# First feed-forward of a two-layer decoder: where the rounded halves, the third comparison and one ternary chunk stand in the engines' programs

## The edit

`BESIDE`: the pieces 14 and 15 get one ternary chunk each where they had two and none. `down_pieces`: ScalarE rounds the down weights of piece 8 together with those of piece 9, behind the silu of piece 9. ScalarE rounds the second unit (`h_hi(1)`) behind that and ahead of the chunks of piece 9, where it did so ahead of the silu of piece 10; it takes the third unit's absolute values ahead of piece 11's chunks, and rounds that unit ahead of piece 12's silu, where it did so ahead of piece 14's; the weights' rounding now comes ahead of the chunks' scaling throughout; the last two chunks are scaled together behind the silu of piece 14. On DVE the lower half of the second unit follows the product of piece 9 (before: of piece 10), the third unit's comparison follows the product of piece 11, ahead of its chunks (before: behind them), and that unit's ranks, selection and lower half all come ahead of the product of piece 12 (before: around those of pieces 12 to 14). One chunk follows the last product.

```diff
@@ -957,11 +957,15 @@
             return g.wgu[:, v - C0 + 2, y].rearrange("p (j t) -> p j t", j=M)
 
 
-        BESIDE = (0, 0, 2, 2) + (0, 0, 0, 0) + (3, 3, 3, 3) + (3, 3, 2, 0)
+        BESIDE = (0, 0, 2, 2) + (0, 0, 0, 0) + (3, 3, 3, 3) + (3, 3, 1, 1)
 
         def chunks(n):
 
             return range(sum(BESIDE[:n]), sum(BESIDE[:n + 1])) if n >= 0 else ()
+
+        def down_pieces(n):
+
+            return () if n == 2 * M else (n - 1, n) if n == 2 * M + 1 else (n,)
 
         d_load = (s["wd_load0"], s["wd_load1"])
 
@@ -1031,8 +1035,10 @@
                     if n + 2 < NPIECE:
                         gate_up_lo(pool, g, n + 2)
                     c, j = n // M, n % M
-                    pool.wait_ge(s["wd_hi"], n + 1)
-                    lo_part(pool, wd[:, c % 2, j, 1], draw[:, n % 2], wd[:, c % 2, j, 0]).then_inc(s["wd_lo"], 1)
+                    for k in down_pieces(n):
+                        pool.wait_ge(s["wd_hi"], k + 1)
+                        slot = wd[:, k // M % 2, k % M]
+                        lo_part(pool, slot[:, 1], draw[:, k % 2], slot[:, 0]).then_inc(s["wd_lo"], 1)
                     if n > 2 * M:
                         if c == 2:
                             scan_inputs(j - 1)
@@ -1084,8 +1090,14 @@
                     act.wait_ge(s["dt_ps"], ct + 1)
                     act.activation(g.dt[:, ct], dt_bank[ct][:], ACT.Softplus, bias=dt_bias(g, ct)).then_inc(s["dt"], 1)
 
+                def scaled_at(n):
+
+                    if n < NPIECE - 2:
+                        return chunks(n)
+                    return [q for k in (n, n + 1) for q in chunks(k)] if n == NPIECE - 2 else ()
+
                 for c in range(C0):
-                    if c:
+                    if 0 < c < C0 - 1:
                         h_abs(c - 1)
                     for j in range(M):
                         n = M * c + j
@@ -1093,8 +1105,8 @@
                             if n + 2 >= RING:
                                 act.wait_ge(s["gu_ps"], n + 3 - RING)
                             gate_up_hi(act, g, n + 2)
-                        if c >= 2 and j == 2:
-                            h_hi(c - 1)
+                        if n == M * (C0 - 1):
+                            h_hi(C0 - 2)
                         if n == 3:
                             for ct in range(CT):
                                 softplus(ct)
@@ -1109,14 +1121,19 @@
                             low_in()
                             for ct in range(CT):
                                 skipped(ct)
-                        for q in chunks(n):
+                        if n == M * (C0 - 1) - 1:
+                            h_abs(C0 - 2)
+                        for k in down_pieces(n):
+                            d_hi(k)
+                        if n == 2 * M + 1:
+                            h_hi(1)
+                        for q in scaled_at(n):
 
                             act.wait_ge(t_load[q % NT_BUF], 16 * (q // NT_BUF + 1))
                             act.wait_ge(s["t_mrec"], 1)
                             weight = chunk(q)[0]
                             act.activation(traw[:, q % NT_BUF], traw[:, q % NT_BUF], ACT.Identity, bias=magic[:],
                                            scale=mrec[:, weight:weight + 1]).then_inc(s["t_scaled"], 1)
-                        d_hi(n)
                         if c == 1 and j == M - 1:
                             h_hi(0)
                 for v in (C0 - 1, C0):
@@ -1218,25 +1235,23 @@
                 dve.memset(magic[:], MAGIC)
                 dve.memset(ones[:], 1.0).then_inc(s["ones"], 1)
 
-                ahead = ((compare,), (rank_a,), (), ())
-                behind = ((), (), (rank_b,), (select, h_lo))
-                beside = ((compare, rank_a), (rank_b, select), (), ())
+                ahead = ((), (), (), ()), ((compare,), (rank_a,), (), ()), ((compare, rank_a), (rank_b, select), (), ()), (
+                    (rank_a, rank_b, select, h_lo), (), (), ())
+                behind = ((), (), (), ()), ((), (), (rank_b,), (select, h_lo)), ((), (h_lo,), (), ()), ((), (), (), ())
                 for c in range(C0):
                     for j in range(M):
-                        if c:
-                            for step in (ahead if c == 1 else beside)[j]:
-                                step(c - 1)
-                        elif j == 2:
+                        for step in ahead[c][j]:
+                            step(c - 1)
+                        if c == 0 and j == 2:
                             means()
                         dve.wait_ge(s["sg"], M * c + j + 1)
                         if c >= 2:
                             dve.wait_ge(s["h_lo"], c - 1)
                         dve.tensor_tensor(h[:, c % 2, j], sg[:, j % 2], up[j % 2][:], ALU.mult).then_inc(s["h"], 1)
-                        if c == 1:
-                            for step in behind[j]:
-                                step(0)
-                        if c >= 2 and j == 2:
-                            h_lo(c - 1)
+                        for step in behind[c][j]:
+                            step(c - 1)
+                        if c == 2 and j == M - 1:
+                            compare(2)
                         for q in chunks(M * c + j):
                             ternary(q)
                 for step in (compare, rank_a, rank_b, select):
```

## What the kernel has to compute

```python
h = silu(x @ w_gate) * (x @ w_up)                 # x 4 x 512 x 512, h 4 x 512 x 2048
a = abs(h.reshape(..., 512, 4))
_, idx = top_k(a, 2)                              # the two largest of each four are kept
mask = (pos == idx[..., 0:1]) | (pos == idx[..., 1:2])
out = (h.reshape(..., 512, 4) * mask).reshape(...) @ w_down
...
scale = 1.0 / clip(mean(abs(w)), 1e-05)           # second layer's w1, w2, w3
wq = clip(round(w * scale), -1.0, 1.0) / scale
```

## The kernel as it stood

| what | value |
|---|---|
| median of 3 runs | 678.16 us |
| the profiled execution's own time | 676.17 us |
| its span, first to last instruction of the slowest core | 674.1 us |
| busy in the span: PE, DVE, ACT, POOL | 590.0, 493.7, 395.2, 381.3 us |
| spans of the 8 cores | 669.1 to 674.1 us |
| granted clock of the 8 cores, mean | 0.945 to 0.958 |
| first product of this feed-forward to its last | 138.1 to 265.0 us |
| TensorE's waits between 180 and 290 us | 3.2 for the lower half of h, 2.4 for that of the last unit, 2.1 for a product |

### Profiler output for the unedited kernel

How to read it: one execution, slowest core, us unless ns; L and a number is a source line. 1 busy time by engine, 2 the same in 40 slices (tenths; PEclk the granted TensorE clock), 3 DMA queues, 4 the chain that set the end, 5 groups by cost and what they waited for, 6 DMA issues and landing times.

```text
span 674.1 us, 8180 instructions; the slowest of 8 cores (669.1 to 674.1 us)
## 1 busy us (share of the span) xinstructions
PE 590.0 (88%) x2634; PEld 440.1 (65%) x2634; DVE 493.7 (73%) x771; ACT 395.2 (59%) x708; POOL 381.3 (57%) x352
## 2 busy tenths in 40 slices
PE   1878899899999899895779979999999999999765
PEld 0666664677787677674567757677676868776422
DVE  2587569616989899846787877878787888885474
ACT  4476647478356545233768655767676676766324
POOL 2135563154826554025579997787979697665200
PEclk9998999997999798896798979999999999999969
DMA  8715362165717974303513434342514442217000
GB/s 248 237 59 147 111 177 74 33 199 171 202 53 216 260 184 143 116 0 69 150 32 71 106 71 106 54 107 49 99 45 75 101 55 70 56 33 257 1 0 32
DMA packets 32681, 71.91 MB, mean 107 GB/s; under 512 B 5584, under 2 KB 10960, under 8 KB 32000
## 3 DMA queue, kind: packets, MB, share of 16 engines
q1 hardware_dynamic: 32640, 71.40, 40.3%
HBM read 60.97 MB, written 4.92 MB: 98 GB/s over the span
## 4 chain that ended last, share of the span: by engine, by line
PE 33%; DVE 11%; issue 4%; ACT 3%; POOL 2%; DVEq 0%; ACTq 0%
PE pair_o L2235 7%; PE pair_o L2218 5%; PE pair_t L2269 3%; DVE scan_state L2082 3%; PE pair_g L111 2%; PE pair_g L113 2%; PE pair_g L112 2%; PE pair_s L111 2%; PE pair_s L113 2%; PE pair_s L112 2%; PE pair_s L2205 2%; PE pair_s L2206 2%; DVE X L2077 1%; DVE pair_nmax L2064 1%; DVE pair_qr_swapped L2042 1%
## 5 line engine op out<-in xcount | busy, mean ns | idle before, releaser
L2082 DVE TENSOR_TENSOR_SCAN scan_state<-scan_da,scan_state 128x512 f32<-128x512 f32 x64 | 101.3, 1583 | 5.9 <-POOL scan_state L1860 5.2
L1860 POOL TENSOR_TENSOR scan_state<-scan_u,scan_rows_b 128x512 f32<-128x512 f32 x64 | 99.1, 1550 | 0.8 <-DMA scan_rows_c<-bc_dram 0.8
L1874 POOL TENSOR_TENSOR scan_state<-scan_state,scan_rows_c 128x256 f32<-128x256 f32 x64 | 53.5, 836 | 49.3 <-DVE scan_state L2082 49.3
L2064 DVE TENSOR_REDUCE pair_nmax<-pair_s 128x1 f32<-128x512 f32 x64 | 43.8, 684 | 36.8 <-PE pair_s L2206 36.8
L2235 PE MATMUL pair_o<-pair_pt,pair_v 128*128 128x256 f32 x256 | 62.6, 389 | 6.4 <-DVE X L2077 6.4
L1876 POOL TENSOR_TENSOR scan_y<-scan_y,scan_state 128x256 f32<-128x256 f32 x64 | 58.1, 908 | 5.0
L2235 PEld LDWEIGHTS pair_o<-pair_pt,pair_v 128*128 128x128 f32 x256 | 48.9, 194 | 16.4 <-issue 9.1
L111 PE MATMUL bank<-ffn_xt,ffn_wgu 128*128 128x512 f32 (+1 forms) x144 | 55.0, 382 | 5.2 <-DVE ffn_h L1234 3.5
L1992 ACT COPY pair_pt<-pair_t 128x512 f32<-128x512 f32 x64 | 37.5, 585 | 35.1 <-PE pair_t L2269 35.0
L112 PE MATMUL bank<-ffn_xt,ffn_wgu 128*128 128x512 f32 (+1 forms) x144 | 54.4, 377 | 0.0
L113 PE MATMUL bank<-ffn_xt,ffn_wgu 128*128 128x512 f32 (+1 forms) x144 | 54.3, 377 | 0.0
(11 more groups left out here) (299 smaller groups left out, 1632.2 us busy)
## 6 DMA issues: line engine op xcount, KB each, us to landing
ternary_raw<-in_ffn_w SPq DMA_DIRECT2D x24, 352.0 KB, 5.0
down_raw<-in_ffn_w SPq DMA_DIRECT2D x16, 512.0 KB, 5.5
ternary_abs<-in_ffn_w SPq DMA_DIRECT2D x20, 352.0 KB, 5.0
base<-in_pair_w SPq DMA_DIRECT2D x8, 576.0 KB, 5.2
wq_dram<-ternary_quant SPq DMA_DIRECT2D x24, 176.0 KB, 2.7
base<-in_ffn_w SPq DMA_DIRECT2D x16, 256.0 KB, 4.7
scan_rows_b<-bc_dram SPq DMA_DIRECT2D x16, 256.0 KB, 5.2
pair_wo<-in_pair_w SPq DMA_DIRECT2D x8, 512.0 KB, 6.0
```

The source lines that it names most:

```text
L1860: pool.tensor_tensor(st[:, m % 3], g.u[:, ct], rows_b[:, n % NROW], ALU.mult).then_inc(s["dbu"], 1)
L1874: pool.tensor_tensor(own, own, rows_c[:, n % NROW], ALU.mult).then_inc(s["z"], 1)
L2064: dve.tensor_reduce(nmax[:, q:q + 1], sc[q % 2][:], AX_X, ALU.max, negate=True).then_inc(s["nmax"], 1)
L2082: dve.tensor_tensor_scan(st[:, n % 3], da[:, n % 2], st[:, n % 3], 0.0, ALU.mult, ALU.add).then_inc(s["scan"], 1)
```

## Timing with the edit

The edit cost 1.1% of the run time.

The changed kernel took 686.38 us (median of 5 runs) and the kernel before 679.73 us (5 runs): a ratio of 1.0106, 95% interval 1.0076 to 1.0135. It is slower by about 7 us; 677.8 was forecast, and 686.38 lies above the range.

The account below looks back on a forecast made before the run. TensorE was taken as the bound, held up by DVE's late halves; 5.8 us freed and about 3 us regained were offset by a new 8 to 10 us wait and 2.6 us of clock: 677.8 us, 8 in 10 between 672 and 684.

Parts of the forecast that it names:

- TensorE's old wait for the second unit's lower half: First feed-forward: the half is ready about 213, before TensorE asks; up to 5.8 us come free but are not kept.
- The third unit's comparison starts 4.8 us sooner: On DVE, ahead of the twelfth piece's ternary chunks: it starts about 230 instead of 234.82 and takes up to 6.81 us.
- The chain from comparison to product 12: On DVE: comparison 6.8, chunks 3, ranks to lower half 11.1 us from 230, putting the thirteenth product at 251, before 243.01.
- A new wait before piece 14: TensorE may not start the fifteenth piece before the thirteenth product: 8 to 10 us wait, then lowered clock, 2.6 us.
- The last product comes at the same moment as before: Sixteenth piece ends near 263, before near 261.5; its product stays near 265, as no two chunks stand ahead of it.
- The rival named: DVE's chain ahead of the thirteenth product, stretched by GpSimd sharing, ends near 257: 685 to 692 us; no separate chance given.

## Afterwards

### Why the prediction was wrong

The main cause of the outcome, a ratio of 1.0106 or about 7 us: in VectorE's (DVE's) program the third unit's ranks, selection and lower half now stand ahead of the product of piece 12, and TensorE's piece 14 waits for that product. It came 67.5 us after the product of piece 7, where it came at 56.1 (medians of the cores). Of these 11.4 us about half is work moved ahead of it. The other half is DVE standing idle for ScalarE, 11.4 us up to that product against 5.7: ternary chunks had been what DVE did while ScalarE took absolute values and rounded, and with the unit's steps ahead of the chunks those waits stand bare, while one silu comes late. Behind product 12 TensorE has two pieces left, and DVE no longer sets the pace; from there to the last product it took 16.5 us and not 22.0, so 5.9 us are left at the last product. The greater share is the third unit's: with its steps put back wholly the kernel took 680.40 us, a ratio of 1.0025, and with its ranks, selection and halves alone put back 1.0049. How the loss divides between the moved work and the bare waits is read from the trace and not shown by a run. With three of the waits filled by four chunks, DVE idled 2.8 us less and the last product came 1.9 us sooner, but product 12 came no sooner (67.4 us): the gain was that the last silu was no longer late.

- **TensorE's old wait for the second unit's lower half goes away, and the low clock with it: right, though less was gained.** The 3.24 us are gone and the clock from 213 to 226 us is 1.00, where it was 0.80. The half was forecast ready 26.7 us after product 7 (213 less 186.32) and was ready at 31.2, still ahead of TensorE. TensorE ended piece 13 at 55.2 us, where 54.7 was forecast. The prediction also said that this gain would not be kept.
- **The third unit's comparison starts 4.8 us sooner: this is the first step that failed.** Counted from product 7, it was forecast at 43.7 us (230 less 186.32) and came at 47.7 (238.00 less 190.32), 0.8 sooner than the 48.5 of before. I took products 8 to 11 to come as before. They came late by 2.2, 3.6, 6.0 and 4.5 us in the median of the cores. Two steps of the second unit ran beside GpSimd's subtractions, which the earlier roundings had brought forward: the comparison took 7.93 us instead of 5.70 and the selection 4.76 instead of 2.50. The lower half went ahead of the chunks of piece 9 with a wait of 1.37 us. The gate and up weights of piece 13 are loaded by the queue behind the stores of those chunks, so their load was issued 37.7 us after product 7 instead of 31.7 (228.03 less 190.32, 218.03 less 186.32). ScalarE waited 4.53 us for it ahead of silu 11; in the kernel before it had waited 4.49 us for the same load, so the wait is not new, but it ended 43.4 us after product 7 instead of 39.3, and product 11 was late by as much. These are the lines of the changed kernel (the queue's store and load, ScalarE's rounding), then ScalarE's line of the kernel before, and GpSimd's subtraction in the changed kernel:

```profile
227.19 0.33 SPq L988 DMA_DIRECT2D wq_dram<-ternary_quant  x1
...
228.03 0.45 SPq L977 DMA_DIRECT2D down_raw<-in_ffn_w  x1
```

```profile
233.75 1.05 ACT L132 CAST ffn_wgu<-down_raw 128x1024 fp32r<-128x1024 f32 x1 [4.53 <-DMA down_raw<-in_ffn_w]
```

```profile
225.58 1.04 ACT L132 CAST ffn_wgu<-down_raw 128x1024 fp32r<-128x1024 f32 x1 [4.49 <-DMA down_raw<-in_ffn_w]
```

```profile
203.31 2.77 POOL L117 TENSOR_TENSOR ffn_wgu<-down_raw,ffn_wgu 128x1024 fp32r<-128x1024 f32 x1 [0.58 <-ACT ffn_wgu L132]
```

- **The chain from comparison to product 12 takes 20.9 us: near.** It took 19.98 (238.00 to 257.98): the comparison 4.52 and not 6.8, the chunks 5.86 and not 3, ranks to lower half 9.60 and not 11.1. Product 12 was forecast 64.7 us after product 7 and came at 67.7 on the profiled core, 3.0 late: the lateness of the comparison (4.0) less what the chain took less (about 1).
- **A new wait before piece 14 of 8 to 10 us, 2.6 us of lower clock behind it: right in kind, the wait too small in size.** The eight cores waited 12.1 to 14.5 us, 13.26 on the profiled one. The clock was 0.57 over the 13 us from 253 to 266, which is 5.6 us of them, part of it while TensorE still stood idle. TensorE is at its lower level, 1.2 GHz, for the first half of piece 14 behind the wait (a granted clock of 0.50 from 258.8 to 264). Pieces 14 and 15 took 13.65 us together, where the two pieces before them took 11.1: the lower clock cost 2.6 us, the size that was forecast.
- **The last product comes at the same moment as before: wrong, and with it the forecast.** It was put at 78.7 us after product 7 and came at 83.6 on this core, 84.0 in the median: 3.0 us from product 12, and 2.0 behind it. The 2.0 are an error of the prediction's own sum: it left 12 us from product 12 (251) to the end of the sixteenth piece (263), which holds the two pieces but only about 1 us of the 2.6 that it named for the clock. TensorE needed 14.5 us (257.98 to 272.46), and the product came 1.5 us behind that. From there on the work was indeed the same (16.0 us to the first sum, 15.4 before).
- **The rival named** was the chain ahead of product 12 stretched by GpSimd, product 12 near 257, with 685 to 692 us. Product 12 came at 257.98 and the time was 686.38. But that chain as a whole was about 1 us shorter than forecast, its chunks stretched and its steps shorter, and the lateness came from the products ahead of it; the rival has the right time by another way, which is luck.

The deeper error of the reasoning was to look for TensorE's waits and to leave the products of pieces 8 to 11 where they were, though the order of DVE's and ScalarE's steps ahead of them had changed. With product 12 moved ahead of the third unit's steps, product 12 came 8.6 us sooner, product 13 stood behind the steps instead, the wait of TensorE turned up before piece 15 (9.64 us), and the kernel took 686.47 us. Put differently: the wait before piece 14 was where the loss was seen.

What stays open: how much of the 2 to 3 us outside the third unit's part is the sharing with GpSimd, how much the late load of piece 13, and how much the bare wait; no run took these apart.

### What to carry to other kernels

When an engine that sets the pace hands work to another and waits for it, what stands between the two steps in its queue is what pays for the wait: before moving a step forward past such filler, count the round trip (here 2.0 us for each rounding or set of absolute values of 128x2048) as part of its price. Judge a reordering by the pacing engine's idle and busy time over the whole stretch, since a single wait of TensorE that is moved away may turn up one piece later; and look where the pace passes to another engine (here to TensorE behind product 12), as the first engine's idle time behind that point is no measure of the loss. And follow what is queued behind the moved work: here a weight load stood behind stores that stood behind DVE.

### What the runs showed of the hardware

DVE's operations with two SBUF operands were stretched when GpSimd subtracted at the same time: the same comparison of a unit took 5.70 us with one subtraction of 3.44 us beside it and 7.93 with two of 6.2 in all, the selection 2.50 alone and 4.76 with GpSimd's three operations beside it. The stretch does not go by GpSimd's busy time alone: the third unit's comparison in the changed kernel took 4.60 us with 4 us of GpSimd's work beside it. The Trainium skill, GPSIMD Engine Reference, section 1 (Specifications), says that GpSimd's SBUF interfaces are shared with VectorE, with contention when DVE's instruction has two SBUF inputs; by that rule, the trace agrees. A ternary step with one tensor input was stretched as well: 0.52 us alone, 2.19 at 210.51 us in the kernel before, with a subtraction of GpSimd from 209.91 to 212.32.

TensorE's granted clock fell around long and short waits: the stretch of 13 us with 3.24 us of idle TensorE in the kernel before had 0.80, the one behind and around the 13.26 us in the changed kernel 0.57. After 2.07 us of idle time ahead of 254.04 us in the kernel before, matmuls took 0.63 us from 255.04 on, where they had taken 0.39. With 1.09 us of idle time ahead of 218.01 us in the changed kernel the stretch stayed at 1.00.
